# GCN residual layer norm on one core: the last tile's scaling split over three engines

## The edit

Columns 0 to 127 of the last tile are scaled by GpSimd, behind a wait of its own for the last root. VectorE scales the columns 128 to 415 (288 of them; 352 before), ScalarE the columns 416 to 511 (96; 160 before), both where it subtracts the mean and where it scales. The store waits for a third semaphore.

```diff
-    DA = 352
+    DM, DA = 128, 416
...
+        ln_first = sem("ln_first")
...
                 sp.wait_ge(ln_done, j + 1)
                 if i == LAST:
                     sp.wait_ge(ln_right, 1)
+                    sp.wait_ge(ln_first, 1)
...
                 nc.gpsimd.tensor_tensor(rstd[:, e:e + 1], mv[:, e, 1:2], mhalf[:, :],
                                         ALU.pow).then_inc(rstd_done, 1)
+
+            z = position(LAST)
+            e = z % NX
+            pool.wait_ge(rstd_done, NT)
+            nc.gpsimd.tensor_scalar(xs[:, e, 0:DM], xs[:, e, 0:DM], mv[:, z % 2, 0:1], rstd[:, z % 2:z % 2 + 1],
+                                    ALU.subtract, ALU.mult).then_inc(ln_first, 1)
...
             dve.wait_ge(right_done, 1)
             dve.wait_ge(rstd_done, NT)
-            nc.vector.tensor_scalar(xs[:, e, 0:DA], xs[:, e, 0:DA], mean, rstd[:, z % 2:z % 2 + 1],
+            nc.vector.tensor_scalar(xs[:, e, DM:DA], xs[:, e, DM:DA], mean, rstd[:, z % 2:z % 2 + 1],
                                     ALU.subtract, ALU.mult).then_inc(ln_done, 1)
```

## The computation

```
def adjacent_mat(adj):
    adj = adj + eye(N)
    deg = sum(adj, axis=1)
    dinv = where(deg > 0, deg ** -0.5, 0)
    return dinv[:, None] * adj * dinv[None, :]
S = adjacent_mat((A + A.T) * 0.5)
y = (A @ S) @ x
out = layernorm(x + y, eps=1e-5)     # over the 512 columns
# x is 1354 x 512, A is 1354 x 1354, all float32
```

## The kernel as it stood

| | us |
|---|---|
| median of 3 runs | 173.3 (173.01 to 173.56) |
| the profiled execution, its own time | 172.96 |
| its span in the profile | 171.2 |
| TensorE busy in the span | 165.1 (96%) |
| VectorE, ScalarE, GpSimd busy | 106.2, 53.2, 23.5 |

### One profiled run, no edit

The page is one execution under the profiler, slowest core; times in us unless marked ns, Lnnn a source line. Parts: engine busy times, 40 slices in busy tenths (PEclk is TensorE's granted clock), DMA queues, the critical chain, the costliest instruction groups (busy, mean ns, idle before and its releaser), DMA issues.

```text
span 171.2 us, 2314 instructions
## 1 busy us (share of the span) xinstructions
PE 165.1 (96%) x849; PEld 145.0 (85%) x849; DVE 106.2 (62%) x208; ACT 53.2 (31%) x76; POOL 23.5 (14%) x42
## 2 busy tenths in 40 slices
PE   6999999999999999999999999999999999999990
PEld 6988888888888888999988888889999988888880
DVE  6798996978998239285146178455312347677542
ACT  2144444434442339282137221111132311110002
POOL 2213431432441000000000011010000001211101
PEclk9999999999999999999999999999999999999999
DMA  5999999999982900003002004311210001441111
GB/s 158 400 413 412 406 407 411 409 244 289 413 235 60 298 0 0 4 13 84 0 0 59 16 0 123 123 61 65 68 56 0 0 4 61 123 123 61 61 65 63
DMA packets 9276, 24.77 MB, mean 145 GB/s; under 512 B 1302, under 2 KB 1814, under 8 KB 9264
## 3 DMA queue, kind: packets, MB, share of 16 engines
q1 hardware_dynamic: 8832, 24.03, 41.1%
q10 hardware_dynamic: 432, 0.58, 1.0%
HBM read 20.32 MB, written 2.88 MB: 136 GB/s over the span
## 4 chain that ended last, share of the span: by engine, by line
PE 96%; DVE 1%; POOL 0%; issue 0%; ACT 0%; POOLq 0%; ACTq 0%
PE bank L766 12%; PE bank L768 12%; PE bank L767 12%; PE bank L829 10%; PE bank L838 10%; PE bank L833 10%; PE bank L779 7%; PE bank L777 7%; PE bank L778 7%; PE bank L763 4%; PE bank L773 2%; PE bank L772 2%; PE bank L789 2%; PE bank L784 1%; PE bank L783 1%
## 5 line engine op out<-in xcount | busy, mean ns | idle before, releaser
L483 ACT ACTIVATE w_hi<-AT 128x640 fp32r<-128x640 f32 (+1 forms) x21 | 15.5, 742 | 42.8 <-PE bank L768 30.9
L766 PE MATMUL bank<-u_hi,w_hi 128*128 128x512 f32 (+1 forms) x65 | 25.3, 389 | 0.0
L768 PE MATMUL bank<-u_hi,w_lo 128*128 128x512 f32 (+1 forms) x65 | 25.1, 386 | 0.0
L767 PE MATMUL bank<-u_lo,w_hi 128*128 128x512 f32 (+1 forms) x65 | 25.1, 386 | 0.0
L637 DVE TENSOR_TENSOR w_lo<-AT,w_hi 128x640 fp32r<-128x640 f32 (+1 forms) x21 | 17.2, 823 | 10.2 <-ACT w_hi L483 10.1
L396 POOL TENSOR_TENSOR rstd<-mv,mhalf 128x1 f32<-128x1 f32 x11 | 6.0, 550 | 109.6 <-DVE mv L657 109.6
L829 PE MATMUL bank<-v_hi,w_hi 128*128 128x512 f32 x72 | 17.9, 391 | 0.0
L838 PE MATMUL bank<-v_hi,w_lo 128*128 128x512 f32 x72 | 17.8, 389 | 0.0
L833 PE MATMUL bank<-v_lo,w_hi 128*128 128x512 f32 x72 | 17.8, 389 | 0.0
L833 PEld LDWEIGHTS bank<-v_lo,w_hi 128*128 128x128 f32 x72 | 13.5, 188 | 2.8
L838 PEld LDWEIGHTS bank<-v_hi,w_lo 128*128 128x128 f32 x72 | 13.5, 188 | 2.9
(11 more groups left out here) (94 smaller groups left out, 292.3 us busy)
## 6 DMA issues: line engine op xcount, KB each, us to landing
AT<-in_adjt SPq DMA_DIRECT2D x9, 677.0 KB, 16.8
xs<-in_x SPq DMA_DIRECT2D x21, 256.0 KB, 4.4
ring_early<-in_adj SPq DMA_DIRECT2D x7, 677.0 KB, 17.2
out<-xs SPq DMA_DIRECT2D x11, 256.0 KB, 2.0
ring_own<-in_adj SPq DMA_DIRECT2D x2, 677.0 KB, 11.3
ring_own<-in_adj SPq DMA_DIRECT2D x2, 256.0 KB, 3.9
t_hi<-t_hi SPq DMA_DIRECT2D x2, 253.9 KB
ring_own<-in_adj SPq DMA_DIRECT2D x1, 338.5 KB
```

The lines of the kernel that those rows point to most:

```text
L483: nc.scalar.activation(at_part(w_hi, n), at_source(n), ACT.Copy).then_inc(h_hi_done, 1)
L766: nc.tensor.matmul(dst, hi, v_high, start=first, stop=False)
L767: nc.tensor.matmul(dst, hi, v_low, start=False, stop=False)
L768: return nc.tensor.matmul(dst, lo, v_high, start=False, stop=last)
```

## On the chip

The kernel needs nearly the same time, 0.36% more.

| | before | after |
|---|---|---|
| median of 12 runs each, us | 173.05 | 173.66 |
| range, us | 172.87 to 173.56 | 173.43 to 174.21 |
| ratio after to before | | 1.0036, 95% interval 1.0027 to 1.0045 |
| the profiled execution, its own time, us | 172.96 | 173.59 |
| its span, us | 171.2 | 171.8 |

The change made the kernel 0.36% slower, 0.61 us (by the interval 0.47 to 0.78 us). The time is inside the predicted range. The forecast of no measurable change is not met: the interval lies wholly above 1, and most of it above the 0.3% that the prediction would count, on the side that had got a chance of 0.17.

What follows compares the result with a forecast made beforehand. The prediction took the tail behind the last matmul to set the end. VectorE's small saving and GpSimd's probable lateness summed to -0.03 to +0.15 us, likeliest +0.05 us, giving 173.35 us, range 172.95 to 173.9 us.

Steps and rivals of the forecast that it cites:

- The forecast of no measurable change: Whole kernel: 173.35 us, likeliest +0.05 us; chances 0.09 faster, 0.74 same, 0.17 slower.
- the 0.3% that the prediction would count: Whole kernel: the smallest change that would count, 0.3% or 0.52 us.
- The root sets the start of all three shares: Tail behind the last matmul: all shares wait for GpSimd's root; only the 0.46 us behind it can shrink.
- VectorE's 288 columns take about 0.43 us and ScalarE ends as early: Last tile's scaling: VectorE ends 0.03 us earlier, ScalarE as early or earlier; saving at most 0.03 to 0.05 us.
- GpSimd starts between 168.2 and 168.4 us: Last tile's scaling: GpSimd first passes its own semaphore, with up to 0.24 us idle seen behind its memset.
- GpSimd needs 0.29 to 0.46 us for a 128x128 operation: Last tile's scaling: GpSimd ends between 168.5 and 168.85 us, probably last by 0.0 to 0.15 us.
- the sum of -0.03 to +0.15 us: Tail: total of VectorE's saving and GpSimd's probable lateness, likeliest +0.05 us.
- The strongest way to the other side: Tail: VectorE's scaling holds GpSimd up until 168.7; store 0.45 to 1.0 us later, 173.9 us; slower had chance 0.17.

## Afterwards

### Why the time was inside the range, and why it was slower all the same

**The main cause.** GpSimd scales 128 columns in 0.80 us by itself, where VectorE's 352 columns, with ScalarE beside it, had taken 0.46 us. All shares start together behind the root, so the slowest sets the store, and it became GpSimd's: it ended 0.50 us behind VectorE's (169.30 against 168.80 us). The tail, from the start of the last statistics to the store, grew from 1.92 to 2.43 us, by 0.51 us. With VectorE's share left out, so that its scaling cannot hold GpSimd up, the tail was still 2.28 us: 0.36 of the 0.51 us are GpSimd's own slowness.

**The second cause.** The other 0.15 us come with VectorE's operation beside it: GpSimd's took 0.93 us instead of 0.80. With VectorE's operation stretched to 0.81 us, GpSimd's took 1.32 us and again ended 0.51 us behind VectorE's. With VectorE reading from PSUM instead it was back at 0.80 us, and the kernel, with its whole result computed, at 1.0024 (1.0011 to 1.0037) of before, against 1.0036 (1.0027 to 1.0045) with the change; those intervals overlap, so the size of this second part rests on the traces.

**Nothing else.** With GpSimd's part undone and the rest of the cut kept (VectorE 416 columns, ScalarE 96), the ratio to before was 1.0004 (0.9994 to 1.0015).

Point by point:

- *The root sets the start of all three shares, and the store and its landing stay as they are*: right. The starts were 168.36 to 168.37 us, 0.1 us behind the root's end, and from the store to the end of the span it was 2.4 us in both kernels.
- *VectorE's 288 columns take about 0.43 us and ScalarE ends as early*: right, 0.43 and 0.38 us. The most that the change could give back, by the prediction, was 0.03 to 0.05 us. The 64 columns that each of them lost were worth only that, since most of their short operations is fixed: VectorE needs 0.50 us for 416 columns and 0.43 for 288.
- *GpSimd starts between 168.2 and 168.4 us*: right, 168.37 us, together with the other two.
- *GpSimd needs 0.29 to 0.46 us for a 128x128 operation*: this is the step that failed. It was taken from rows of other operations, a select by index and a sum of two operands. The scaling has one operand from the tile and two more that come from memory as scalars. In a run in which GpSimd did both on a spare buffer, it took 0.80 us and a sum of that shape 0.46 us. Both the scalars (0.07 to 0.09 us each) and something in the operation itself (0.64 us even with both numbers written into the instruction) are slower. So GpSimd became the last by 0.50 us, and not by 0.0 to 0.15, and the sum of -0.03 to +0.15 us should have been +0.36 us before any blocking.
- *The 0.46 us as the upper end of that row*: it was the lower end. The kernel before has ten such 128x128 sums on GpSimd. Two took 0.46 us, in stretches where VectorE was not reading two tensors from SBUF; the other eight took 0.77 to 1.45 us. Each of the eight fell beside a VectorE operation that had started before it and reads two tensors in SBUF, and each ended 0.31 to 0.33 us behind that operation's end. One of them, with VectorE's operation:

```profile
16.75 1.28 DVE L614 SCALAR_TENSOR_TENSOR w_lo<-ring_own,dinv,w_hi 128x1024 fp32r<-128x1024 f32 x1
...
17.22 1.14 POOL L387 TENSOR_TENSOR ring_early<-ring_early,ident 128x128 f32<-128x128 f32 x1
```

  So the block could be read, with its length, from the trace of before; the prediction left it out of its sum and put it into a rival.
- *The strongest way to the other side: GpSimd is held up while VectorE works, and the store leaves 0.45 to 1.0 us later, at 173.9 us*: the tail did grow by 0.51 us, but the mechanism was the smaller part of it, 0.15 us. GpSimd was not started anew behind VectorE (0.43 + 0.80 us would be 1.23, it was 0.93): its first 0.30 us passed beside it. The middle of 0.45 to 1.0 us, on the 173.3 us of before, is moreover 174.0 and not 173.9 us, so the range ended inside this rival.
- *No measurable change, within 0.3%, as the likeliest case*: wrong by a little. The measured 0.36% has an interval of 0.27 to 0.45%. That the range held 173.66 us was luck in two ways. It reached up to 173.9 us only because it had been stretched for the blocking, while what made most of the loss, GpSimd's own time, was sized wrong in the sum. And it was built on 173.3 us, the median of 3 runs, where 12 runs gave 173.05: from there the same sum and margins give 173.10 us and a range of 172.70 to 173.65 us, just short of what was measured.

What stays open is why GpSimd's scaling is slower than its sum of two operands: no run here looks inside the operation, and the sum was measured at 128 columns only, so it is not shown how much of the difference is fixed and how much goes by the column. Of VectorE's side the rows show that the doubled rate is not needed to block: operations with two tensors in SBUF, at more than 1 ns a column (1024 columns in 1.28 us), did it too. Whether one with a single tensor in SBUF blocks without the doubled rate was not tried.

### What to carry to other kernels

When operations that start together are shared out again, give an engine only as much as it does in the time of the others, and price it by a row of the very same operation, operand kinds included: here another operation of that engine with the same shape differed by a factor of 1.7. Read all rows of an operation and not the shortest: their spread shows what the engine waits for beside others. In a tail of operations of 0.4 us, taking a fifth of the columns from VectorE saved 0.03 us, while a third engine brings its whole fixed time. By this case's numbers (0.39 us and 3.3 ns a column, against the 0.46 us there were before) GpSimd could have taken some 20 columns without ending later than the others, and next to nothing would have been gained; this is an estimate that leaves blocking out. Before GpSimd is set to work beside VectorE, look at what VectorE does then: from SBUF to SBUF it held GpSimd up, out of PSUM it did not.

### What the runs showed of the hardware

- GpSimd's scaling with two scalars from memory takes 0.39 us for 2 columns, 0.80 for 128, 1.22 for 256: 3.3 ns a column, six times VectorE's 0.53 ns. The Trainium skill, "GPSIMD Engine Reference", section 4.1 "Engine selection", has it the other way round: against VectorE, elementwise operations with two inputs are about twice as slow on GpSimd, and those with one input run at roughly line rate. Here the form with one tensor input took 0.64 to 0.80 us and the two-input sum 0.46 us for 128 columns, and the measurement decides.
- An unbroken row of VectorE operations can keep GpSimd waiting for microseconds. In a run with extra GpSimd operations on a spare buffer in the middle of the kernel, the 128-column scaling of 0.80 us took 4.63 us once. GpSimd's timeline, and VectorE's of that stretch:

```profile
74.28 4.63 POOL L406 TENSOR_SCALAR ring_own<-ring_own 128x128 f32<-128x128 f32 x1
```
```profile
74.33 1.57 DVE L720 TENSOR_TENSOR t_lo<-AT,t_hi 74x1354 fp32r<-74x1354 f32 x1 [0.66 <-ACT t_hi L528]
75.82 0.55 DVE L652 SCALAR_TENSOR_TENSOR w_lo<-S,dinv,w_hi 128x330 fp32r<-128x330 f32 x1
76.29 0.82 DVE L668 TENSOR_TENSOR w_lo<-AT,w_hi 128x640 fp32r<-128x640 f32 x1
77.03 0.56 DVE L652 SCALAR_TENSOR_TENSOR w_lo<-S,dinv,w_hi 128x330 fp32r<-128x330 f32 x1
77.50 0.82 DVE L668 TENSOR_TENSOR w_lo<-AT,w_hi 128x640 fp32r<-128x640 f32 x1
78.52 0.56 DVE L652 SCALAR_TENSOR_TENSOR w_lo<-S,dinv,w_hi 128x330 fp32r<-128x330 f32 x1 [0.20 <-ACT w_hi L501]
```

  Five operations with two operands in SBUF follow without a gap from 74.33 to 78.32, and GpSimd ends at 78.91, 0.59 us behind the first gap: it got in at none of the seams. That is not so at every seam: in the kernel before, GpSimd's sum at 9.12 us, of 0.80 us, ended at 9.92, 0.33 us behind one such VectorE operation (8.91 to 9.59) and beside the next (from 9.52), which follows without a gap.
- How much of GpSimd's scaling passes beside VectorE depends on the start. Started together with VectorE's operation, it ended 0.50 and 0.51 us behind it. In the run with the extra operations, one that started 0.20 us after VectorE's (87.88 and 87.68 us) took 1.29 us and ended 0.66 us behind it: of its 0.80 us only 0.14 had passed.
- What happens when GpSimd is under way first depends on the operation. Beside its scaling, a VectorE operation with two operands in SBUF was not delayed, and did not delay it. This one, in the run with the extra operations, fell inside GpSimd's 256-column scaling (70.87 to 72.09 us), which took its usual 1.22 us:

```profile
71.31 0.56 DVE L652 SCALAR_TENSOR_TENSOR w_lo<-S,dinv,w_hi 128x330 fp32r<-128x330 f32 x1 [2.20 <-ACT w_hi L501]
```

  Beside its sum, VectorE was delayed. In the kernel before, VectorE's subtraction of 128x512 took 0.68 us in the four cases where GpSimd was not already at work on a sum, and 0.82 to 0.83 us in the five where the sum went on for another 0.27 to 0.29 us. Without it, and with it (GpSimd at its sum until 18.36 us):

```profile
14.01 0.68 DVE L583 TENSOR_TENSOR v_lo<-xs,v_hi 128x512 fp32r<-128x512 f32 x1
...
18.07 0.83 DVE L583 TENSOR_TENSOR v_lo<-xs,v_hi 128x512 fp32r<-128x512 f32 x1
```
